# A transposed copy of the Sinkhorn kernel matrix, additions ahead of the absorption, and low parts by VectorE, in a two-layer mixing and feed-forward kernel

### What does this kernel compute?

```python
# layer 0, for each of 4096 rows of 512 = 4 streams x 128 (x gathered through L0_cond first)
def sinkhorn_log(logits, num_iters=50, tau=0.1):
    Z = logits / tau
    def step(carry, _):
        u, v = carry
        u = -logsumexp(Z + v[..., None, :], axis=-1)
        v = -logsumexp(Z + u[..., :, None], axis=-2)
        return ((u, v), None)
    (u, v), _ = scan(step, (zeros, zeros), None, length=num_iters)
    return exp(Z + u[..., :, None] + v[..., None, :])

H_res = (1 - g) * I + g * sinkhorn_log(x_norm @ W_res.T + H_res_base)   # 4 x 4 for each row
H_pre, H_post = softmax(...), softmax(...)
y = einsum('btnc,btn->btc', x_streams, H_pre) @ W_branch
x = x + einsum('btij,btjc->btic', H_res, x_streams) + einsum('btc,btn->btnc', y, H_post)

# layer 1 (its input is x @ w_eff.T, w_eff from a quantised 512 x 512 weight)
h = relu(hidden @ up_w) ** 2                     # 512 -> 1024
shared = h @ down_w                              # 1024 -> 512
routed = (hidden @ fc1_w @ expert_w) * sum(top_2(hidden @ gate_w)) @ fc2_w
x = x + layernorm(shared + routed, gamma, beta)
```

### What does the change do?

- The exponential of the logarithms is written twice, to `kep` and, with rows and columns exchanged, to `kepT` in the same PSUM bank; the column half of an iteration multiplies `kepT`, so that its sum runs over neighbouring elements.
- `add_routed(q, 1)` stands behind one unit of iterations; before, it stood behind the remaining units up to the absorption, the absorption itself and one unit more. The absorption of quarter 1 comes after 6 units in place of 8, and the iterations taken ahead for quarter 3 are 2 units in place of 3.
- ACT's part of the absorption stands one tile later in its order, right in front of its work on the transposed rows of group 1.
- For the first four tiles VectorE makes the low part from PSUM and the high part after the next tile's mixing; ACT's fp32 copy and GpSimd's subtraction are gone there. GpSimd waits for the logarithms of quarter 1 before it goes on.

```diff
--- before.py
+++ after.py
@@ -28,7 +28,7 @@
 UNROLL = 3
 UNITS = (SINK - 2) // UNROLL
 assert SINK == 2 + UNROLL * UNITS
-ABSORB = 8
+ABSORB = (8, 6, 8, 8)
 INV_TAU = 10.0
 RMS_EPS = 1.1920929e-07
 LN_EPS = 1e-05
@@ -164,6 +164,7 @@
         lgp = RB[:, 0:QT * NH].rearrange("p (t n) -> p t n", t=QT)
         gtp = RB[:, 256:256 + GT * 2 * NE].rearrange("p (t n) -> p t n", t=GT)
         kep = KB[:, 0:QT * NS * NS].rearrange("p (t i j) -> p t i j", t=QT, i=NS)
+        kepT = KB[:, QT * NS * NS:2 * QT * NS * NS].rearrange("p (t j i) -> p t j i", t=QT, i=NS)
 
 
         ld_cond = sem("ld_cond")
@@ -229,7 +230,8 @@
         MIX = DS * (NS + 1)
         MIXA = NS * (NS + 1)
         M3 = 5
-        SKA = 5
+        SKR = 5
+        SKA = 7
         L0T = 2 * QT
         YT = 2 * NG
         LOOPT = L0T + YT
@@ -262,7 +264,7 @@
         GATES_AT = 2
         BRANCH_AT = 4
         LAYER0_AT = 1
-        ADV = (0, 2, 3, 0)
+        ADV = (0, 2, 2, 0)
         Z = 4
         POST, SMX, XP, COEF, AB = 11, 2, 6, 3, 3
 
@@ -470,7 +472,8 @@
             branch_input(0, 0)
             inverse_rms(1, 2 * L0T, 0)
             inverse_rms(1, 2 * L0T, 1)
-            low_rows(0, 0)
+            pool.wait_ge(T_ev, RING)
+            pool.wait_ge(sk_ready, SKR + 3)
             pool.wait_ge(ld_late, 16 * 3)
 
             def quarter(q, par, more, prepares):
@@ -756,6 +759,7 @@
 
             for j in range(GT):
                 rows(0, 0, j)
+            pe.wait_ge(X_ev, GT - 1)
             with pe.Fori(0, NQ - 2) as q:
                 quarter(q, RING + LOOPT * q, True, True)
             quarter(NQ - 2, RING + LOOPT * (NQ - 2), True, False)
@@ -847,8 +851,10 @@
             layer0(0, 0, 0)
 
             def sink(q, k, o, i, func):
-                act.wait_ge(sk_ready, SKA * q + k)
+                act.wait_ge(sk_ready, SKR * q + k)
                 nc.scalar.activation(o, i, func).then_inc(sk_act, 1)
+
+            lzT = lz[:, :, :, :].rearrange("p t i j -> p t j i")
 
             def sink_logits(q):
                 sink(q, 1, soft[:, :, :, :], soft[:, :, :, :], ACT.Exp)
@@ -856,10 +862,12 @@
 
             def sink_kernel(q):
                 sink(q, 3, kep, lz[:, :, :, :], ACT.Exp)
+                sink(q, 3, kepT, lzT, ACT.Exp)
 
             def sink_absorb(q):
                 sink(q, 4, lns[:, :, :, :], uv[:, :, :, :], ACT.Ln)
                 sink(q, 5, kep, lz[:, :, :, :], ACT.Exp)
+                sink(q, 5, kepT, lzT, ACT.Exp)
 
             sink_logits(0)
             sink_kernel(0)
@@ -936,11 +944,11 @@
                             squares(q, t - 1)
                         if j == 2:
                             normalise(q, t - 2)
-                            if more and g == 0:
-                                sink_absorb(q + 1)
                             squares(q, t - 1)
                         if j == 3:
                             normalise(q, t - 2)
+                            if more and g == 0:
+                                sink_absorb(q + 1)
                     if g == 0:
                         parts_of(q, 1)
                 if more:
@@ -951,7 +959,9 @@
                 normalise(q, GT + 2)
                 normalise(q, GT + 3)
 
-            parts_of(0, 0)
+            for j in range(GT):
+                act.wait_ge(X_ps, j + 1)
+                copy(x1T[0][:, :, j * P:(j + 1) * P], UB[j % 2][:, :].rearrange("p (k n) -> p k n", k=KC)).then_inc(X_hi, 1)
             sink_logits(1)
             sink_kernel(1)
             with act.Fori(0, NQ - 2) as q:
@@ -1092,7 +1102,7 @@
                               red[:, 1, :, :].unsqueeze(2).to_broadcast([P, QT, NS, NS]))
                 step(v.tensor_reduce(red[:, 0, :, :], lz[:, :, :, :], AX.X, ALU.max))
                 v.tensor_tensor(lzr[:, :, :, :], lz[:, :, :, :], rows, ALU.subtract).then_inc(sk_ready, 1)
-                dve.wait_ge(sk_ready, SKA * q + 2)
+                dve.wait_ge(sk_ready, SKR * q + 2)
                 step(v.tensor_reduce(red[:, 1, :, :], lzr[:, :, :, :].rearrange("p t i j -> p t j i"), AX.X, ALU.max))
                 v.tensor_tensor(lz[:, :, :, :], lzr[:, :, :, :], cols, ALU.subtract).then_inc(sk_ready, 1)
 
@@ -1106,9 +1116,9 @@
                 served(q, 2)
                 step(v.tensor_reduce(red[:, 0, :, :], kt[:, :, :, :], AX.X, ALU.add))
                 step(v.reciprocal(uv[:, 0, :, :], red[:, 0, :, :]))
-                served(q, 3)
-                step(v.tensor_tensor(kt[:, :, :, :], kep, uv[:, 0, :, :].unsqueeze(3).to_broadcast([P, QT, NS, NS]), ALU.mult))
-                step(v.tensor_reduce(red[:, 1, :, :], kt[:, :, :, :].rearrange("p t i j -> p t j i"), AX.X, ALU.add))
+                served(q, 4)
+                step(v.tensor_tensor(kt[:, :, :, :], kepT, uv[:, 0, :, :].unsqueeze(2).to_broadcast([P, QT, NS, NS]), ALU.mult))
+                step(v.tensor_reduce(red[:, 1, :, :], kt[:, :, :, :], AX.X, ALU.add))
                 step(v.reciprocal(uv[:, 1, :, :], red[:, 1, :, :]))
                 hold()
                 assert n[0] == POST
@@ -1128,9 +1138,9 @@
             def absorb(q):
 
                 n = AB * q
-                dve.wait_ge(sk, sink_step(q, 1 + UNROLL * ABSORB))
+                dve.wait_ge(sk, sink_step(q, 1 + UNROLL * ABSORB[q]))
                 hold().then_inc(sk_ready, 1)
-                dve.wait_ge(sk_act, SKA * q + 4)
+                dve.wait_ge(sk_act, SKA * q + 5)
                 v.tensor_tensor(lz[:, :, :, :], lz[:, :, :, :], lns[:, 0, :, :].unsqueeze(3).to_broadcast([P, QT, NS, NS]),
                                 ALU.add).then_inc(ab, 1)
                 dve.wait_ge(ab, n + 1)
@@ -1139,7 +1149,7 @@
                 v.memset(uv[:, 1, :, :], 1.0).then_inc(ab, 1)
                 dve.wait_ge(ab, n + 2)
                 hold().then_inc(ab, 1)
-                dve.wait_ge(sk_act, SKA * q + 5)
+                dve.wait_ge(sk_act, SKA * q + 7)
                 hold()
 
             def sink_step(q, it):
@@ -1188,9 +1198,9 @@
                 if k == 2:
                     return v.reciprocal(uv[:, 0, t, :], red[:, 0, t, :])
                 if k == 3:
-                    return v.tensor_tensor(kt[:, t, :, :], kep[:, t, :, :], uv[:, 0, t, :].unsqueeze(3).to_broadcast(full), ALU.mult)
+                    return v.tensor_tensor(kt[:, t, :, :], kepT[:, t, :, :], uv[:, 0, t, :].unsqueeze(2).to_broadcast(full), ALU.mult)
                 if k == 4:
-                    return v.tensor_reduce(red[:, 1, t, :], kt[:, t, :, :].rearrange("p t i j -> p t j i"), AX.X, ALU.add)
+                    return v.tensor_reduce(red[:, 1, t, :], kt[:, t, :, :], AX.X, ALU.add)
                 return v.reciprocal(uv[:, 1, t, :], red[:, 1, t, :])
 
             def iterations(q, it, count):
@@ -1229,8 +1239,8 @@
                 n = COEF * q
                 dve.wait_ge(sk, sink_step(q, SINK - 1))
                 cr = coef[:, :, 0:16]
-                v.tensor_tensor(cr.rearrange("p t (i j) -> p t i j", i=NS), kt[:, :, :, :],
-                                uv[:, 1, :, :].unsqueeze(2).to_broadcast([P, QT, NS, NS]), ALU.mult).then_inc(coef_st, 1)
+                v.tensor_tensor(cr.rearrange("p t (i j) -> p t j i", i=NS), kt[:, :, :, :],
+                                uv[:, 1, :, :].unsqueeze(3).to_broadcast([P, QT, NS, NS]), ALU.mult).then_inc(coef_st, 1)
                 dve.wait_ge(coef_st, n + 1)
                 v.tensor_scalar(cr, cr, gsig[:, 2:3], None, ALU.mult).then_inc(coef_st, 1)
                 dve.wait_ge(coef_st, n + 2)
@@ -1241,9 +1251,9 @@
             first_sums(0)
             softmaxes(0)
             iterations(0, 0, 1)
-            units(0, 0, ABSORB)
+            units(0, 0, ABSORB[0])
             absorb(0)
-            units(0, ABSORB, UNITS - ABSORB)
+            units(0, ABSORB[0], UNITS - ABSORB[0])
             last(0)
 
             def routing(q, g):
@@ -1270,15 +1280,23 @@
                 v.scalar_tensor_tensor(z[:, t % 4, :], SB[t % 2][:, :], 1.0, rts[:, t % 2, :], ALU.mult, ALU.add,
                                        accum_out=zsum[:, t % 4:t % 4 + 1]).then_inc(sh_rd, 1)
 
+            def low_row(t):
+                s = slice(t * P, (t + 1) * P)
+                dve.wait_ge(X_hi, t + 1)
+                hold()
+                v.tensor_tensor(x1T[1][:, :, s], UB[t % 2][:, :].rearrange("p (k n) -> p k n", k=KC), x1T[0][:, :, s],
+                                ALU.subtract).then_inc(X_ev, 1)
+
             for t in range(GT):
                 mixing(0, t, 0, RING)
+                if t:
+                    low_row(t - 1)
+            low_row(GT - 1)
+            dve.wait_ge(X_ev, GT)
+            hold().then_inc(lo_ok, GT)
 
             def quarter(q, par, more, prepares):
 
-
-                def sinkhorn(c, count):
-                    if more:
-                        units(q + 1, c, count)
 
                 def early(c, t):
                     if more:
@@ -1296,17 +1314,22 @@
                 add_routed(q, 0)
                 if more:
```

(17 more changed lines are left out.)

### What did one profiled run look like?

The page is one execution under the profiler, slowest core; times in us unless marked ns, Lnnn a source line. Parts: engine busy times, 40 slices in busy tenths (PEclk is TensorE's granted clock), DMA queues, the critical chain, the costliest instruction groups (busy, mean ns, idle before and its releaser), DMA issues.

```text
span 805.6 us, 11719 instructions
## 1 busy us (share of the span) xinstructions
PE 711.4 (88%) x2810; PEld 469.4 (58%) x2810; DVE 615.0 (76%) x3104; ACT 289.0 (36%) x572; POOL 373.7 (46%) x466
## 2 busy tenths in 40 slices
PE   5899989117992999999988999999989999999994
PEld 3774458115751676657645767566557557656751
DVE  7898999999999979659999796889998935700000
ACT  2362335113310454435214535252145135225321
POOL 3013355028140881149247831384488269334624
PEclk9999988757996899999998999999999999999998
DMA  7302033000003010011020110120001012000001
GB/s 221 145 5 101 0 102 135 0 0 2 0 2 117 27 53 14 2 39 66 0 102 32 36 39 0 39 66 1 13 28 40 27 40 66 1 13 14 27 13 39
DMA packets 20178, 33.61 MB, mean 42 GB/s; under 512 B 3976, under 2 KB 5128, under 8 KB 20128
## 3 DMA queue, kind: packets, MB, share of 16 engines
q1 hardware_dynamic: 20128, 33.06, 12.2%
HBM read 24.66 MB, written 8.39 MB: 41 GB/s over the span
## 4 chain that ended last, share of the span: by engine, by line
PE 47%; DVE 30%; issue 12%; POOL 6%; ACT 2%; DVEq 1%; DMA 1%; POOLq 0%; SPq 0%; ACTq 0%
PE sb L528 19%; PE ub L528 10%; PE rb L528 10%; PE tb L528 6%; DVE uv L1194 5%; DVE red L1193 4%; DVE x L1164 4%; DVE uv L1189 4%; DVE red L1187 3%; DVE kt L1185 3%; DVE kt L1191 3%; PE ub L671 1%; POOL x1T_lo L441 1%; POOL ybr L402 1%; DVEq L1201 1%
## 5 line engine op out<-in xcount | busy, mean ns | idle before, releaser
L528 PE MATMUL sb<-dn,rT 128*128 128x512 f32 x512 | 234.1, 600 | 21.4 <-DVE z L1270 21.4
L528 PEld LDWEIGHTS sb<-dn,rT 128*128 128x128 f32 x512 | 95.9, 193 | 119.9 <-issue 93.5
L1164 DVE SCALAR_TENSOR_TENSOR x<-h,coef,x 128x128 f32<-128x128 f32 x448 | 149.5, 386 | 0.2
L363 POOL TENSOR_TENSOR held<-none 128x1 f32<-128x1 f32 x68 | 16.0, 236 | 249.7 <-ACT junk L889 165.6
L1270 DVE SCALAR_TENSOR_TENSOR z<-sb,rts 128x512 f32<-128x512 f32 x32 | 21.6, 674 | 107.5 <-issue 87.7
L1193 DVE TENSOR_REDUCE red<-kt 128x16 f32<-128x64 f32 (+1 forms) x356 | 81.8, 267 | 1.7 <-DVE kt L1191 0.3
L528 PE MATMUL ub<-x1T_hi,w_hi 128*128 128x512 f32 x256 | 72.4, 405 | 1.8 <-ACT x1T_hi L767 1.0
L441 POOL TENSOR_TENSOR x1T_lo<-hT,x1T_hi 128x512 fp32r<-128x512 f32 x32 | 46.6, 1462 | 59.2 <-ACT hT L767 59.2
L1194 DVE RECIPROCAL uv<-red 128x16 f32<-128x16 f32 (+1 forms) x356 | 71.8, 239 | 1.2
L1189 DVE RECIPROCAL uv<-red 128x16 f32<-128x16 f32 (+1 forms) x356 | 71.6, 239 | 0.0
L528 PE MATMUL ub<-x1T_hi,w_lo 128*128 128x512 f32 x256 | 69.3, 393 | 0.0
(11 more groups left out here) (196 smaller groups left out, 1237.7 us busy)
## 6 DMA issues: line engine op xcount, KB each, us to landing
xin<-in_x_dram SPq DMA_DIRECT2D x32, 256.0 KB, 4.4
x<-in_x_dram SPq DMA_DIRECT2D x32, 256.0 KB, 2.7
out_dram<-x SPq DMA_DIRECT2D x32, 256.0 KB, 2.0
dn<-in_L_ffn_up_w_dram SPq DMA_DIRECT2D x1, 2048.0 KB, 10.9
dn<-in_L_ffn_down_w_dram SPq DMA_DIRECT2D x1, 2048.0 KB, 10.6
h<-in_L_cond_weight_dram SPq DMA_DIRECT2D x1, 1024.0 KB, 8.2
z<-in_L_ffn_fc_w_dram SPq DMA_DIRECT2D x2, 512.0 KB, 8.9
rT<-in_L_cond_weights_dram SPq DMA_DIRECT2D x4, 64.0 KB, 4.9
```

Of the source, the lines that this page charges most:

```text
L528: return nc.tensor.matmul(o, lhsT=l, rhs=r, start=start, stop=stop)
L1164: v.scalar_tensor_tensor(xs, src, c, xs, ALU.mult, ALU.add).then_inc(mix, 1)
```

### What were the times without the change?

| | before |
|---|---|
| median of 3 runs (lowest to highest) | 810.4 us (805.9 to 810.41) |
| profiled execution: its time, its span | 807.39 us, 805.6 us |
| PE, PEld, DVE busy | 711.4 us (88%), 469.4 us (58%), 615.0 us (76%) |
| ACT, POOL busy | 289.0 us (36%), 373.7 us (46%) |
| chain that ended last, by engine | PE 47%, DVE 30%, issue 12%, POOL 6%, ACT 2% |
| PE waiting for DVE: the transposes of the mixed rows (L671) | 37.4 us in 4 waits, longest 22.5 us |
| PE waiting for DVE: the shared product (L528, bank sb) | 21.4 us in 3 waits |
| DVE, from 187 to 260 us | busy 69.9 of 73 us |
| DVE, from 290 to 355 us | busy 55.0 of 65 us |
| one iteration, both halves, at 232.73 us | 1.71 us to the next |
| the first four mixings, each 20 operations (L1164) | 5.07, 5.28, 7.07, 5.28 us |
| GpSimd's four subtractions for the low parts there (L441) | 4.06, 1.48, 4.12, 1.28 us |
| granted clock of TensorE, 245 to 260 and 260 to 275 us | 0.63, 0.80 |

### What happened to the run time?

Faster: a run takes 3.4% less time than it did.

| | before | after |
|---|---|---|
| median (lowest to highest), 4 runs each | 808.9 us (805.9 to 810.41) | 780.51 us (778.91 to 784.48) |
| ratio of the times | | 0.9661, 95% interval 0.9611 to 0.971 |
| profiled execution: its time, its span | 807.39 us, 805.6 us | 784.48 us, 782.7 us |
| PE waiting for an addition on VectorE | 21.4 us in 3 waits | none |

The account below looks back on a forecast made before the run. After the preparation TensorE was taken to set the end, except where VectorE holds it up. Stops 21.4, slow clock 3 and preparation 4 made 28 us; with 1 for small waits, 781 us was expected, range 774 to 790.

Parts of the forecast that it names:

- The main cause: Shared product of tile 3, quarters 0 to 2: all three stops for the addition of tile 1 vanish, 21.4 us.
- the slow clock behind the stops: Quarters 0 and 1: matmuls after the long stops, and transposes behind them, run at the slower clock; about 3 us.
- The small waits on ScalarE and GpSimd near 600 us: Near 600 us: small waits on ACT and GpSimd, for which 1 us was added to the gain.
- 4 us in the preparation, all on the path: Preparation: 49 iterations of quarter 0, each 0.08 us shorter, give 4 us while TensorE waits for the first mixing.
- in later quarters the same saving only makes slack: Quarters after quarter 0: the 0.08 us saved per iteration only makes slack and was given no term in the sum.
- The low parts: about zero: First mixings: three subtractions cost 2 us, GpSimd's work beside them goes; about zero together, VectorE starts quarter 1 2.5 us later.
- The danger named: Quarter 0, ACT's copies of transposed rows: late VectorE stops TensorE as long as before; 809 us, or 815 with another unit's delay.

### Why was the prediction right in its total, and where its steps missed?

The prediction gave 781 us (774 to 790); 780.51 us was measured.

**The main cause was named rightly.** The shared product of tile 3 waited in quarters 0, 1 and 2 for the addition of tile 1, which stood in VectorE's order behind units of iterations and the absorption: 15.11, 4.90 and 1.43 us. With the additions in front, the changed kernel shows no wait of TensorE on an addition. With the new order alone, neither the transposed copy nor the new low parts, the kernel took 787.14 us beside 808.78 of the kernel before, which is 21.6 of the 28.4 us (ratio 0.9727, with everything 0.9661). The timeline of DVE in the changed kernel shows the addition of tile 1 at 238.42 us, close to the 236 forecast, where TensorE wants it some 9 us later:

```profile
232.32 0.69 DVE L1280 SCALAR_TENSOR_TENSOR z<-sb,rts 128x512 f32<-128x512 f32 x1
...
238.42 0.63 DVE L1280 SCALAR_TENSOR_TENSOR z<-sb,rts 128x512 f32<-128x512 f32 x1
...
246.11 0.99 DVE L1144 TENSOR_TENSOR lz<-lz,lns 128x128 f32<-128x128 f32 x1 [2.11 <-ACT lns L855]
247.14 2.40 DVE L1147 TENSOR_TENSOR lz<-lz,lns 128x128 f32<-128x128 f32 x1
```

**Missed: the slow clock behind the stops, put at 3 us, took 5.1, and other losses hid it.** In quarters 0 and 1 the kernel before loses 1.2 us each in the two matmuls behind the stop, and from the first to the fourth transposes of group 1 it takes 7.94 and 7.73 us, where the changed kernel takes 6.47 both times: 2.7 us. Together that is 5.1 us. The granted clock from 245 to 275 us was 0.63 and 0.80 before; in the changed kernel it was 1.00 from 245 to 260. These are stretches of the two levels, 1.2 and 2.4 GHz, after TensorE had stood still. But the changed kernel's trace has slow matmuls in places where the kernel before has none. The same eight matmuls behind a wait of 0.9 us for ScalarE, in the changed kernel (granted clock 0.58 from 272 to 276 us) and in the kernel before (1.00 from 288 to 292 us), PE:

```profile
272.52 1.81 PE L531 MATMUL ub<-x1T_hi,w_lo 128*128 128x512 f32 x4
274.13 1.91 PE L531 MATMUL ub<-x1T_lo,w_hi 128*128 128x512 f32 x4
```

```profile
288.36 1.08 PE L528 MATMUL ub<-x1T_hi,w_lo 128*128 128x512 f32 x4
289.28 1.08 PE L528 MATMUL ub<-x1T_lo,w_hi 128*128 128x512 f32 x4
```

This costs 1.6 us, the same thing at 586 us (0.58 from 586 to 590) 1.6 more, and matmuls that stay slow for longer behind the first mixings 1.2: 4.3 us. The slow spell near 272 us shows at its place in three of the eight profiles, the changed kernel's, that of the new order alone and that of one unit more ahead of quarter 0's absorption; why it comes there is open. The small waits on ScalarE and GpSimd near 600 us, forecast at 1 us, did go: 1.2 us. From the first transposes of mixed rows to the end the two traces differ by 24.4 us. That this equals 21.4 and 3 is luck: 21.4, 5.1 and 1.2, with about 1 for the first mixings and the end of quarter 2, less 4.3.

**Missed: "4 us in the preparation, all on the path".** The iterations got faster about as forecast, 1.60 us against 1.69. But the preparation has an absorption in its middle, and ScalarE serves it only after it has copied the folded weights, which come from TensorE. Where the folding was slow, VectorE stood there for 4.51 us in the changed kernel and 5.5 us with the copy alone, against 2.21 and 2.32 us in two kernels without the copy. What the copy saved ahead of the absorption became waiting. Behind it the saving is real: from ScalarE's logarithm of the absorption to the first transposes it takes 51.9 us with the copy (three kernels) and 53.7 us without it (the same two), 1.8 us. The profile of the kernel before had a quicker folding; ScalarE waited 1.07 us for VectorE there, so that a faster VectorE could have won at most that much ahead of the absorption. By these numbers the copy is worth 1.8 to 2.9 us in the preparation (an estimate), not 4. With one unit more in front of that absorption the wait was 0.32 us and the first transposes came 5.7 us earlier than in the changed kernel, at a folding as slow; the timed ratio, 0.966 as for the changed kernel, doesn't resolve what that is worth in the median.

**Missed: "in later quarters the same saving only makes slack".** In the kernel with the new order alone, VectorE finished the iterations for quarter 3 too late: TensorE stood 2.81 us at the shared product of tile 7 in quarter 2 and ran slowly behind it, 4.5 us in all, which the changed kernel does not have. Putting the unit of iterations that the change moves into quarter 2 back into quarter 1 left the stop at 2.71 us and the time at a ratio of 0.9752, against 0.9727. The stops that the order removes had given VectorE time; with them gone it is nearly fully busy from the absorption to the end of quarter 2, and the transposed copy supplies what is lacking. Alone, the copy gave 3.1 us (ratio 0.9964, 0.9937 to 0.9991). So the order takes the three stops away, and that no new one opens behind them rests on the copy. No kernel was run with the order and the copy but without the new low parts; that the copy takes this stop away is read from the traces, as the low parts change quarter 0 alone.

**The total was partly luck.** The forecast took 29.4 us off a median of 810.4. The kernel before measured 808.9 over four runs, and 28.4 us came off, 23.5 to 31.5 by the interval of the ratio. The parts that the traces show, 24.4 us from the first transposes on and 1.8 to 2.9 in the preparation, add up to 26.2 to 27.3, which that interval does not tell from 28.4 or from 29.4.

**The low parts: about zero, as forecast.** Alone they gave a ratio of 0.9993 (0.9968 to 1.0017). The forecast counted three subtractions between the first mixings, 2 us, but two stand there, 1.2 us; the other side is a mixing that took 7.07 us beside GpSimd's work and 5.4 without it. The first four transposes span 17.39 us against 18.15. VectorE began the logarithms of quarter 1 2.7 us after the fourth transposes in place of at once, but with GpSimd held back it did them in 4.6 us in place of 6.7, so the iterations start 0.6 us later, not 2.5. The stop in quarter 0 was still 1.2 us longer with the low parts alone, 16.32 us against 15.11.

**The danger named was real, and narrow.** ScalarE's part of the absorption now stands in front of its copies of the transposed rows, and a late VectorE would hold TensorE there. With the absorption of quarter 1 after 8 units in place of 6, ScalarE waited 7.86 us for VectorE, TensorE stopped 3.37 us, and the four transposes spanned 12.14 us in place of 6.47; the kernel took 787.56 us beside 808.78 of the kernel before (ratio 0.9718, 0.9673 to 0.9764, which overlaps with that of the changed kernel; the stop itself is plain in the trace). In the changed kernel the two meet almost exactly (ACT):

```profile
245.12 0.81 ACT L904 ACTIVATE z<-z,lnr 128x512 f32<-128x512 f32 x1 [1.59 <-POOL lnr L420]
245.84 0.24 ACT L855 ACTIVATE lns<-uv 128x64 f32<-128x64 f32 x1
249.57 0.60 ACT L855 ACTIVATE kb<-lz 128x128 f32<-128x128 f32 x2 [3.49 <-DVE lz L1147]
250.10 0.58 ACT L771 ACTIVATE x1T_hi<-ub 128x512 fp32r<-128x512 f32 x1
```

TensorE's first transposes run from 248.65 us, ScalarE copies them from 250.10, and the second bank lets TensorE run on. The forecast had put the end of this absorption at 243 us, 7 us too early: VectorE reached it at 243.95, waited 2.11 us for ScalarE, and its two additions took 3.4 us (the last section). TensorE did not have to wait, as its transposes came later than forecast too.

### What carries over to other kernels?

Ask of each wait of the bounding engine not only which instruction ended it, but what stood in front of that instruction in its engine's order: a short operation that frees a buffer belongs as far forward as its inputs allow. A faster step is worth nothing ahead of a meeting with a later engine, so cut a serial chain at its meetings and count the saving only behind the last one that still waits. When stops of the bounding engine go, the engines that used them as breathing space can become the next limit; sum up their work between meetings against the new, shorter stage.

### What did the hardware show that was not expected?

**The view of the same tile changes the time of a small sum.** A sum of 64 elements of each partition from SBUF took 0.34 us for a pair of halves when each step of the innermost index was four elements (16 bytes) apart, and 0.25 to 0.26 us with neighbouring elements. The Trainium skill, page "SBUF — State Buffer", section "Door 1: The DMA port swizzle", says that SBUF is read in lines of 16 bytes and that an access which crosses into a new line pays for it. The trace agrees with that direction.

**A small operation of VectorE waits for GpSimd.** In the changed kernel's absorption a `tensor_tensor` on 128x128 took 2.40 us, where the kernel before shows 0.29 us for it in quarters 0 and 1, 1.39 in quarter 2 and 1.88 in the preparation. The timeline of POOL at that time:

```profile
245.04 1.91 POOL L404 TENSOR_TENSOR ybr<-h,coef 128x1024 f32<-128x1024 f32 x1
247.03 2.35 POOL L408 TENSOR_TENSOR xpre<-xpre,ybr 128x1024 f32<-128x1024 f32 x1
```

GpSimd's addition begins at 247.03 us, VectorE's at 247.14, and they end within 0.2 us of each other. The Trainium skill, page "SBUF — State Buffer", section "Who interferes with whom", says that a VectorE operation with two inputs in SBUF and a GpSimd operation that reads SBUF exclude each other, and that the one which comes second stands for the whole of the other. By that rule VectorE's 0.29 us become those 2.4 us; the trace agrees. The new order makes the two meet at the absorptions for quarters 1, 2 and 3 (2.39 to 2.40 us each time; with the absorption of quarter 1 after 8 units again they miss each other there, and the addition takes 0.29 us). This costs VectorE 2.1 us in quarters 0 and 1 and 1.0 us in quarter 2, where it has little to spare.
